# Inverse roots of the query and key norms on ScalarE with a Newton step on GpSimd, window masks as four 64x64 matmuls, and a new order

**Profile.** The page is one execution under the profiler, slowest core; times in us unless marked ns, Lnnn a source line. Parts: engine busy times, 40 slices in busy tenths (PEclk is TensorE's granted clock), DMA queues, the critical chain, the costliest instruction groups (busy, mean ns, idle before and its releaser), DMA issues.

```text
span 122.5 us, 3195 instructions; the slowest of 8 cores (120.7 to 122.5 us)
## 1 busy us (share of the span) xinstructions
PE 110.5 (90%) x1118; PEld 87.4 (71%) x1118; DVE 85.6 (70%) x243; ACT 89.0 (73%) x220; POOL 75.6 (62%) x75
## 2 busy tenths in 40 slices
PE   6849699999999989999999999999989899899880
PEld 4536476768698678678876797787668777678660
DVE  1485899999396696679747973897696065854872
ACT  4172819949987898864999799959937969965440
POOL 0300899999996779968966992299899400410300
PEclk9976999999999999999999999999999999999999
DMA  3899984022000000300000001200000040000001
GB/s 63 157 295 313 306 267 142 25 49 46 5 0 0 5 0 0 87 5 0 0 3 8 0 0 30 65 0 0 0 5 0 0 90 3 3 21 5 0 21 43
DMA packets 3743, 6.32 MB, mean 52 GB/s; under 512 B 542, under 2 KB 1694, under 8 KB 3728
## 3 DMA queue, kind: packets, MB, share of 16 engines
q1 hardware_dynamic: 3728, 6.12, 18.5%
HBM read 4.79 MB, written 0.26 MB: 41 GB/s over the span
## 4 chain that ended last, share of the span: by engine, by line
PE 57%; DVE 14%; ACT 11%; issue 11%; DMA 2%; POOL 1%; DVEq 1%; ACTq 0%; POOLq 0%
PE psum L1105 5%; PE psum L1036 5%; PE psum L1053 4%; PE psum L1015 4%; PE psum L1114 3%; PE psum L928 3%; PE psum L989 3%; PE psum L1044 3%; PE psum L1001 3%; ACT prob L571 3%; PE psum L931 3%; PE psum L929 3%; PE psum L1006 2%; DMA x_in<-in_x 2%; ACT L571 2%
## 5 line engine op out<-in xcount | busy, mean ns | idle before, releaser
L429 POOL TENSOR_TENSOR rstd<-var_eps,minus_half 128x1 f32<-128x1 f32 x12 | 6.6, 552 | 21.6 <-DVE var_eps L686 21.5
L571 ACT ACTIVATE prob<-psum,nmax 128x128 f32<-128x128 f32 x64 | 17.8, 384 | 0.1
L468 POOL TENSOR_TENSOR ka<-ka,kb 128x512 f32<-128x512 f32 x8 | 10.2, 1276 | 8.4 <-DVE kb L764 8.4
L449 POOL TENSOR_TENSOR q_rnorm<-q_ssq_c,minus_half 128x8 f32<-128x8 f32 x8 | 13.2, 1650 | 2.6 <-DVE q_ssq_c L745 2.6
L1105 PE MATMUL psum<-hnT,w_sb 128*114 128x128 f32 (+1 forms) x96 | 14.2, 279 | 0.5 <-ACT hnT L595 0.5
L455 POOL TENSOR_TENSOR qa<-qa,qb 128x512 f32<-128x512 f32 x8 | 10.2, 1276 | 5.2 <-DVE qb L755 5.2
L443 POOL TENSOR_TENSOR k_rnorm<-k_ssq_c,minus_half 128x8 f32<-128x8 f32 x8 | 13.2, 1646 | 0.3 <-DVE k_ssq_c L732 0.3
L1105 PEld LDWEIGHTS psum<-hnT,w_sb 128*114 128x114 f32 (+1 forms) x96 | 11.8, 178 | 1.8 <-ACT hnT L595 1.0
L607 ACT ACTIVATE gl<-psum,b_sb 114x128 f32<-114x128 f32 (+1 forms) x24 | 8.3, 366 | 6.3 <-PE psum L1105 6.1
L771 DVE TENSOR_REDUCE nmax<-psum 128x4 f32<-128x512 f32 x16 | 10.7, 682 | 2.4 <-PE psum L1006 2.3
L928 PE MATMUL psum<-wqkv_hi,hT_hi 128*128 128x512 f32 x24 | 11.8, 492 | 0.3 <-ACT hT_hi L523 0.3
(11 more groups left out here) (125 smaller groups left out, 315.5 us busy)
## 6 DMA issues: line engine op xcount, KB each, us to landing
wqkv_sb<-in_wqkv SPq DMA_DIRECT2D x6, 256.0 KB, 9.9
v_mid<-v_sb SPq DMA_DIRECT2D x8, 130.0 KB, 2.5
w_sb<-in_w SPq DMA_DIRECT2D x1, 682.0 KB
wo_sb<-in_wo SPq DMA_DIRECT2D x1, 512.0 KB, 10.6
late_sb<-in_late SPq DMA_DIRECT2D x1, 450.5 KB, 9.8
decode_sb<-in_decode SPq DMA_DIRECT2D x1, 448.0 KB, 7.5
rotate_sb<-in_rotate SPq DMA_DIRECT2D x1, 384.0 KB, 6.1
w_sb<-in_w SPq DMA_DIRECT2D x1, 342.0 KB
```

Source lines behind the costliest of these rows:

```text
L449: pool.tensor_tensor(q_rnorm[:, n % NT, :], q_ssq_c[:, n % 2], minus_half[:], ALU.pow).then_inc(q_rnorm_ready, 1)
L571: ins = act.activation(prob[:, n % 2, e, j * P:(j + 1) * P], S[e][:, j * P:(j + 1) * P], ACT.Exp, bias=nmax[:, n % 2, e, j:j + 1])
```

**Old kernel.**

| what | before |
|---|---|
| time, median of 3 runs | 124.49 us (124.19 to 124.58) |
| profiled execution, its time and span | 124.5 us, 122.5 us (slowest core; the cores range from 120.7) |
| TensorE matmuls, busy | 110.5 us, 90% |
| VectorE, ScalarE, GpSimd, busy | 85.6, 89.0, 75.6 us |
| share of the chain that ended last | TensorE 57%, VectorE 14%, ScalarE 11%, issue 11%, GpSimd 1% |
| in the first 20 us: TensorE, VectorE busy | 15.72, 13.26 us |
| in the last 10.5 us: TensorE, VectorE busy | 6.33, 6.12 us |
| table loads of ScalarE | 10, 1283 ns each |
| split of one weight on VectorE (L705) | 690 ns |

**Reference program.**

```python
def _layer(x, wqkv, qs, ksc, wo, lg, lb, w1, b1, w2, b2):      # run twice (DEPTH = 2)
    h = shift_token(x)                                         # second half of the features comes from the token before
    q, k, v = jnp.split(h @ wqkv, 3, axis=-1)                  # 8 heads of 64
    q = l2norm(q) * qs; k = l2norm(k) * ksc                    # t / clip(norm(t), 1e-12)
    q, k = rotary_xpos(q, k)
    o = local_attention(q, k, v)                               # windows of 64; each sees itself and the one before
    x = x + o @ wo
    h = shift_token(x)
    h = (h - h.mean(-1)) / jnp.sqrt(h.var(-1) + 1e-05) * lg + lb
    a, g = jnp.split(h @ w1 + b1, 2, axis=-1)
    return x + (a * gelu(g)) @ w2 + b2

xn = _layernorm(x)
s = attention(xn)          # scores xn @ w_dec @ xn.T, strictly causal softmax, tanh of a linear layer
x = x + s * silu(two layers of the above on xn)
```

**Modification.**

- The inverse root of each sum of squares was one power instruction on GpSimd. It becomes a logarithm and an exponential of -ln/2 on ScalarE, and one Newton step in four small GpSimd instructions, each of which waits for the one before.
- The tables of ScalarE are loaded by explicit instructions from two named sets.
- The mask of a score bank was one 128-row matmul; it becomes two of 64 rows and 64 columns, four for the two banks, each in its own quarter of the array.
- The shift of the second norm moves only the half of the features that needs it; the identity matmul goes away, and mean, variance and scaling are done in two halves.
- The addition of eps to the variance moves from VectorE to GpSimd, as does the split of the third weight of layer 0.
- A projection's first matmul waits for the rounded weight only, and the one that needs the low part follows it; the rope tables are made in two steps for each layer.
- All numbers of `ORDER` are new.

```diff
...
-        "q_project": [50, 83, 121, 150, 272, 327, 387, 439],
-        "k_project": [42, 67, 132, 207, 268, 322, 392, 445],
-        "scores": [135, 170, 210, 285, 344, 402, 463, 494],
-        "round_weights": [30, 34, 58, 211, 214, 259],
-        "tables": [43, 247],
-        "inverse_std": [16, 21, 81, 92, 213, 269, 323, 381, 448, 514, 533, 562],
-        "k_inverse": [99, 145, 187, 246, 312, 363, 429, 476],
-        "q_inverse": [72, 124, 168, 224, 291, 341, 411, 454],
...
+        "q_project": [42, 69, 123, 152, 295, 348, 414, 462],
+        "k_project": [38, 103, 133, 195, 287, 354, 425, 477],
+        "scores": [138, 183, 231, 313, 380, 437, 491, 538],
+        "round_weights": [31, 37, 55, 151, 229, 236],
+        "tables": [43, 45, 159, 182],
+        "inverse_std": [15, 20, 79, 95, 232, 288, 349, 410, 478, 551, 563, 592],
+        "k_inverse": [107, 158, 209, 256, 332, 396, 450, 509],
+        "q_inverse": [87, 146, 188, 243, 329, 364, 455, 492],
+        "k_ln": [92, 148, 203, 238, 323, 388, 444, 498],
+        "k_invert": [94, 150, 206, 242, 326, 392, 447, 499],
+        "q_ln": [80, 142, 185, 235, 322, 362, 445, 489],
+        "q_invert": [82, 144, 187, 240, 325, 363, 448, 490],
...
+        win_mask = sb("win_mask", [P, 2 * P], BF16)
         rope_l = sb("rope_l", [P, LAYERS, 4, TPS, DH])
...
 
             def inverse_std(i):
 
+                pool.wait_ge(aggregated, i + 1)
+                pool.tensor_scalar(var_eps[:, i:i + 1], mean_var[:, i, 1:2], EPS, None, ALU.add).then_inc(var_made, 1)
                 pool.wait_ge(var_made, i + 1)
                 pool.tensor_tensor(rstd[:, i:i + 1], var_eps[:, i:i + 1], minus_half[:, 0:1],
                                    ALU.pow).then_inc(rstd_made, 1)
@@ -432,22 +449,32 @@
             def split_weights(k):
 
 
-                i = WEIGHT_ORDER[k]
-                pool.wait_ge(w_rounded, 3 + k + 1)
-                pool.tensor_tensor(wqkv_lo[:, 1, i], wqkv_sb[:, 1, i], wqkv_hi[:, 1, i],
+                l, i = (k + 2) // 3, WEIGHT_ORDER[(k + 2) % 3]
+                pool.wait_ge(w_rounded, k + 3)
+                pool.tensor_tensor(wqkv_lo[:, l, i], wqkv_sb[:, l, i], wqkv_hi[:, l, i],
                                    ALU.subtract).then_inc(w_split[1], 1)
 
+            def newton_step(n, i, square, guess, dst, step):
+
+
+                y, (a, b, c) = guess[:, n % 2], [newton[:, i, j] for j in range(3)]
+                pool.tensor_tensor(a, square[:, n % 2], y, ALU.mult).then_inc(step, 1)
+                pool.wait_ge(step, 3 * n + 1)
+                pool.tensor_tensor(b, a, y, ALU.mult).then_inc(step, 1)
+                pool.wait_ge(step, 3 * n + 2)
+                pool.tensor_scalar(c, b, -0.5, 1.5, ALU.mult, ALU.add).then_inc(step, 1)
+                pool.wait_ge(step, 3 * n + 3)
+                return pool.tensor_tensor(dst[:, n % NT, :], c, y, ALU.mult)
+
             def k_inverse(n):
 
-                pool.wait_ge(k_ssq_ready, n + 1)
-                pool.tensor_tensor(k_rnorm[:, n % NT, :], k_ssq_c[:, n % 2], minus_half[:],
-                                   ALU.pow).then_inc(k_rnorm_ready, 1)
+                pool.wait_ge(k_guessed, n + 1)
+                newton_step(n, 0, k_ssq_c, k_guess, k_rnorm, k_step).then_inc(k_rnorm_ready, 1)
 
             def q_inverse(n):
 
-                pool.wait_ge(q_ssq_ready, n + 1)
-                pool.tensor_tensor(q_rnorm[:, n % NT, :], q_ssq_c[:, n % 2], minus_half[:],
-                                   ALU.pow).then_inc(q_rnorm_ready, 1)
+                pool.wait_ge(q_guessed, n + 1)
+                newton_step(n, 1, q_ssq_c, q_guess, q_rnorm, q_step).then_inc(q_rnorm_ready, 1)
 
             def q_sum(n):
...
@@ -490,6 +517,16 @@
 
         @block.scalar
         def _(act):
+            loaded = []
+
+            def with_tables(name):
+
+                if loaded[-1:] != [name]:
+                    act.preload_act_table_set(name)
+                    loaded.append(name)
+
+            with_tables(EXP_SET)
+
             def dec_masks(_):
...
                 act.activation(q_sq[:, n % 2], heads(Q), ACT.Square).then_inc(q_squared, 1)
 
+            def k_ln(n):
+
+                with_tables(EXP_SET)
+                act.wait_ge(k_ssq_ready, n + 1)
+                act.activation(k_log[:, n % 2], k_ssq_c[:, n % 2], ACT.Ln).then_inc(k_logged, 1)
+
+            def k_invert(n):
+
+                with_tables(EXP_SET)
+                act.wait_ge(k_logged, n + 1)
+                if n >= 2:
+                    act.wait_ge(k_rnorm_ready, n - 1)
+                act.activation(k_guess[:, n % 2], k_log[:, n % 2], ACT.Exp, scale=-0.5).then_inc(k_guessed, 1)
+
+            def q_ln(n):
+
...
@@ -597,6 +663,7 @@
 
             def gelu(n, j):
 
+                with_tables(GELU_SET)
                 l = n // NT
...
-                act.activation(act_set[:, 1:2], act_set[:, 0:1], ACT.Exp)
-
             def dq_copy(s):
                 act.wait_ge(dq_ready, s + 1)
                 act.activation(dq[:], F0[:, 0:SEQ], ACT.Copy).then_inc(dq_copied, 1)
...
 
-            def tables(l):
-
+            def tables(m):
+
+
+                l, first = m // 2, (2, 0)[m % 2]
                 dve.wait_ge((rotate_loaded, late_loaded)[l], 16)
-                for i in range(4):
+                for i in (first, first + 1):
                     ins = dve.tensor_tensor(rope_l[:, l, i], rope_sb[:, i],
                                             qk_scale_sb[l][:, i, :].unsqueeze(1).broadcast_to([P, TPS, DH]),
                                             ALU.mult)
                 ins.then_inc(tables_made, 1)
 
-            def variance(i):
+            def variance(i, width):
                 dve.drain()
-                dve.bn_aggr(mean_var[:, i, :], stats[:, i, :]).then_inc(aggregated, 1)
-                dve.wait_ge(aggregated, i + 1)
-                dve.tensor_scalar(var_eps[:, i:i + 1], mean_var[:, i, 1:2], EPS, None, ALU.add).then_inc(var_made, 1)
+                dve.bn_aggr(mean_var[:, i, :], stats[:, i, 0:width]).then_inc(aggregated, 1)
 
             def normed(dst, src, i):
                 return dve.tensor_scalar(dst, src, mean_var[:, i, 0:1], rstd[:, i:i + 1], ALU.subtract, ALU.mult)
@@ -691,8 +755,8 @@
             def in_stats(u):
 
                 dve.wait_ge(x_loaded[u // TPS], 16)
-                dve.bn_stats(stats[:, u, :], x_in[:, u, :])
-                variance(u)
+                dve.bn_stats(stats[:, u, 0:6], x_in[:, u, :])
+                variance(u, 6)
 
             def in_norm(u):
                 dve.wait_ge(rstd_made, u + 1)
...
@@ -800,16 +864,21 @@
 
             def ffn_stats(n):
 
+                u = n % NT
+                dve.wait_ge(x_done, n + 1)
                 dve.wait_ge(shifted, n + 1)
-                dve.bn_stats(stats[:, NT + n, :], ffn_banks(n)[0][:, 0:D])
-                variance(NT + n)
+                dve.bn_stats(stats[:, NT + n, 0:6], x_att[:, u, 0:HALF])
+                dve.bn_stats(stats[:, NT + n, 6:12], ffn_banks(n)[0][:, 0:HALF])
+                variance(NT + n, 12)
 
             def ffn_norm(n):
 
+                u = n % NT
                 dve.wait_ge(rstd_made, NT + n + 1)
                 if n >= 2:
                     dve.wait_ge(hnT_ready, n - 1)
-                normed(hn[:, n % 2], ffn_banks(n)[0][:, 0:D], NT + n).then_inc(hn_ready, 1)
+                normed(hn[:, n % 2, 0:HALF], x_att[:, u, 0:HALF], NT + n)
+                normed(hn[:, n % 2, HALF:D], ffn_banks(n)[0][:, 0:HALF], NT + n).then_inc(hn_ready, 1)
 
             def hidden(n, j):
 
@@ -919,16 +988,27 @@
                     pe.wait_ge(identity_loaded, 16)
                 pe.transpose(xT_bank(n), (x_res if l else xn)[:, u, :], ident[:]).then_inc(xT_ready, 1)
 
+            def split_done(l, i):
+
+                k = WEIGHT_ORDER.index(i)
+                return (w_split[0], k + 1) if l == 0 and k < 2 else (w_split[1], 3 * l + k - 1)
+
             def project(n, bank, i, done):
 
                 l, s, t, _ = place(n)
                 hi, lo = [h[:, s, t * P:(t + 1) * P] for h in (hT_hi, hT_lo)]
-                pe.wait_ge(w_split[l], WEIGHT_ORDER.index(i) + 1)
+                pe.wait_ge(w_rounded, 3 * l + WEIGHT_ORDER.index(i) + 1)
                 pe.wait_ge(hT_hi_ready, n + 1)
                 pe.matmul(bank, hi, wqkv_hi[:, l, i], start=True, stop=False)
-                pe.matmul(bank, hi, wqkv_lo[:, l, i], start=False, stop=False)
-                pe.wait_ge(hT_lo_ready, n + 1)
-                pe.matmul(bank, lo, wqkv_hi[:, l, i], start=False, stop=True).then_inc(done, 1)
+                if n == 0:
+                    pe.wait_ge(hT_lo_ready, n + 1)
+                    pe.matmul(bank, lo, wqkv_hi[:, l, i], start=False, stop=False)
+                pe.wait_ge(*split_done(l, i))
+                last = pe.matmul(bank, hi, wqkv_lo[:, l, i], start=False, stop=n == 0)
+                if n:
+                    pe.wait_ge(hT_lo_ready, n + 1)
```

(130 more changed lines are left out.)

56 lines of the change are left out of this document (7 added, 49 removed).

**Outcome.** Faster: a run takes 0.61% less time than it did.

| what | before | after |
|---|---|---|
| time, median | 124.58 us (124.19 to 125.33) | 123.79 us (123.52 to 124.23) |
| ratio, with its 95% interval | | 0.9939 [0.9917, 0.9961] |
| profiled execution, its time and span | 124.5, 122.5 us | 123.52, 121.7 us |
| spans of the eight cores | 120.7 to 122.5 us | 120.2 to 121.7 us |
| TensorE matmuls, busy | 110.5 us | 106.2 us |

A forecast was written before the change was run, and what follows sets the result against it. The prediction took TensorE to bound the kernel from 20 to 100 us. Gains of 3.2 us, less 0.7 us for ScalarE and 0.3 us for the last tile's norm, gave -2.2 us: 122.3 us, range 119.9 to 124.9.

The forecast's parts named there:

- TensorE bounds the middle: From 20 to 100 us TensorE is the bound, busy 19.81 and 19.52 of 20 us in two stretches; work leaving it shortens the kernel.
- The term of 1.8 us: Mask matmuls on TensorE: four quarter-size ones take about half of 0.45 us per pass, gaining 8 x 0.22 = 1.8 us.
- The second norm on halves: 0.8 us gained on TensorE, 0.3 us given back at the last tile.: Shift's identity matmuls leave TensorE, 0.1 us per pass, gaining 0.8 us; the last tile's norm in two halves adds about 0.3 us.
- GpSimd is slack, and the latency of the inverse roots stays near 1.3 us, worth little.: Inverse roots: GpSimd work falls some 15 us, 0.15 us per small instruction, sums-to-inverse latency near 1.3 us; already slack, worth little.
- ScalarE's 32 instructions: 0.7 us.: ScalarE gets 32 instructions, 5.9 us in all; in 60 to 80 us two passes need 1.6 us beyond spare, costing about 0.7 us.
- The opening, 0.6 us.: In the opening VectorE is the tight engine; one 690 ns weight split and the eps additions leave it, gaining about 0.6 us.
- The rival, slower by ScalarE (125.8 us).: Late softmax and GELU wait behind new logarithms and exponentials; 4 of 5.9 us reach TensorE as gaps: 125.8 us; slower, chance 0.17.

**Why the prediction was wrong: TensorE's saving came, and waits for GpSimd and on VectorE took it back.**

The prediction said 122.3 us, 2.2 us faster; the kernel took 123.79 us, 0.8 us faster (ratio 0.9939). The direction and the range held, the size did not. The main causes are two costs that it put at almost nothing: the Newton steps on GpSimd (1.75 us in the new order) and the second norm on halves (1.4 us, measured in the old order). Together they outweigh the masks.

- *TensorE bounds the middle, so what leaves it shortens the kernel.* Right for the masks. With them alone in the old kernel and its old order the time was 123.09 us against 124.52 us (ratio 0.9871 [0.9829, 0.9913]), more than the whole change gained. The term of 1.8 us came out near (1.43 us), but in part by luck: it expected the masks to take half of 0.45 us, and in the pass compared they fell from 0.43 to 0.34 us only; the other 0.16 us came from the first score matmuls behind them, which it had not counted. With the old masks put back in the changed kernel it took 124.59 us, the time of before.
- *The second norm on halves: 0.8 us gained on TensorE, 0.3 us given back at the last tile.* This failed. Masks and halves together, in the old order, took 124.51 us, so the halves cost 1.4 us there; in the new order they were not priced alone. They add two VectorE instructions per pass (3.5 us of busy time in all, waits included), and one scaling now reads and writes SBUF: with GpSimd in a 128x512 instruction it took 1.25 and 1.02 us in two of the eight passes, instead of 0.31. TensorE's 0.8 us were counted; VectorE's norm chain, in which each step waits for the last, and its waits for GpSimd were not.
- *GpSimd is slack, and the latency of the inverse roots stays near 1.3 us, worth little.* This is the step that failed most, and the main cause of the small gain: the Newton steps lie on the path that sets the end. The prediction took the 1% of the chain that GpSimd had in the old kernel for slack that would stay; in the new one GpSimd has 26% of it. Each of the four Newton instructions takes 0.20 us, not the 0.15 us guessed, plus 0.07 us of hand-off. From the sum of squares to the inverse it was never 1.3 us: at the least 1.71 us before and 1.61 us after, and for k the mean grew from 2.5 to 4.1 us, since ScalarE comes to the logarithms late. With the Newton step left out the changed kernel took 122.04 us, 1.75 us less, and GpSimd's share fell to 2%. Of this, 1.4 us arise in one place: in the fifth tile pass GpSimd, behind its Newton steps, makes the second norm's inverse deviation so late that VectorE waits 0.41 us for it, and the scaling that follows falls beside a 128x512 instruction of GpSimd and takes 1.24 instead of 0.30 us. GpSimd's work fell by 8.9 us, where some 15 had been forecast, as it also got the additions of eps (12 of 0.22 us) and one weight split (1.28 us).
- *ScalarE's 32 instructions: 0.7 us.* Their work was sized well (205 ns each, 6.6 us, against 5.9). The step from it to 0.7 us does not come out of its own numbers: the eight instructions of two passes make 1.5 us, against 1.25 us of ScalarE's time free between 60 and 80 us, which is 0.2 us too much and not 1.6. Their price is open: the kernel without them and without the Newton step took 125.64 us, 3.6 us more than that without the Newton step alone, and VectorE's waits for GpSimd cover only a part of this. The trace shows one cost the sum had left out: a logarithm of the exponential's table set stands behind a 1.28 us table load after each GELU group that comes before it.
- *The opening, 0.6 us.* Not isolated, but as far as the profiled executions show it is where the 0.8 us come from. On cores of full clock the kernel spans 121.0 us before and after. Before, 90 of 320 cores had a mean granted clock below 0.99, and after, 6 of 72; in the profiled execution of before, the slowest core had 0.57 from 8 to 12 us, where after none fell below 1.00 there. Which part of the new opening does this is not shown. The prediction had a shorter opening in mind, not a clock that holds.
- *The rival, slower by ScalarE (125.8 us).* It did not come (its own terms, with 4 us in place of 0.7, give 125.6). The late logarithms of k are a wait of its kind, but it was not priced.

The new roots are still what the new order needs: with one power instruction in their place, in the same order, the kernel took 130.85 us. In the old order the new roots took 136.64 us. An order with static waits fits one set of durations only, so neither number is the price of the part; what the new order is worth by itself was not measured. The measured parts do not add up to the whole, for they come from two orders: what the rest of the change gives or costs stays open.

**What to carry to other kernels.**

An engine with 1% of the chain is not free when the engine above it gets faster: ask how long its path is, and put no serial steps of small instructions on it, for each costs 0.27 us here with only 8 elements in a partition. What such steps delay on an engine with a fixed order can cost more than they do themselves: here it was the second norm. Price a split of one instruction into two halves on the engine that runs them, and look at where each half reads. Where all engines run in a fixed order, test a part by itself in the order it came from before it is put together with others: here one part alone, the masks with 1.4 us, was worth more than the whole. And look at the cores of full clock beside the slowest one: here the first show no gain, and the second shows 0.8 us.

**What the runs showed of the hardware.**

**VectorE instructions on SBUF wait for GpSimd.** The rope tables of layer 1 take 284 ns each alone and up to 1.37 us beside GpSimd; instructions that read one input from PSUM, such as the rope products (678 to 693 ns), never changed. In the changed kernel, GpSimd and VectorE on one core:

```profile
29.27 1.27 POOL L482 TENSOR_TENSOR qa<-qa,qb 128x512 f32<-128x512 f32 x1
...
29.51 1.18 DVE L743 TENSOR_TENSOR rope_l<-rotate_sb,late_sb 128x128 f32<-128x128 f32 x1
```

GpSimd's sum runs from 29.27 to 30.54 us; the table that starts within it, at 29.51, lasts until 30.69. The Trainium skill, SBUF — State Buffer, section "SBUF: two separate sides", says that a VectorE instruction in a two-port mode, or with two SBUF inputs while the GpSimd one reads SBUF, and a GpSimd instruction take a shared port pair for their whole length and that the other one blocks; the trace agrees for GpSimd's sums, products and weight splits, beside which a table lasts 1.18 to 1.37 us. It differs for the power instruction, which reads SBUF too: in the kernel before, four rope tables took 0.89 us while it ran from 45.63 to 47.28 us, as they do alone, and here the measurement decides. With a product in place of the power instructions the same tables fell beside a 128x512 product and a weight split, took 2.81 us, and the kernel was 2.2% slower.

**Quarter-array matmuls overlap.** Four masks of 64x64, 397 ns each, span 0.41 us. The Trainium skill, TensorEngine Tiling (Array Packing), section "Key Properties", says that tiles load weights and multiply independently; by that the trace agrees. Quarter-size scores held the chain for 0.26 us behind a whole-array mask and for 0.10 us behind quarter-size ones.

**Small GpSimd instructions.** 128x8 products and sums take 198 to 207 ns, a 128x8 power 1644 to 1649 ns, a 128x1 power 553 to 570 ns.
